# A Householder step with v's squared length on VectorE and three small products moved from GpSimd to ScalarE

## What was changed

The sign is no longer kept as a column of its own: VectorE gets `2|x|*[x1>=0]` and subtracts half of `2|x|`. The squared length of v is the square of v's first element plus SIG, on VectorE instead of by four ScalarE instructions; the dot and a product of the y column with the mask stand ahead of the reciprocal. The masked x column (XT4), the scaled column of A (SA1) and minus tau (mt) move from GpSimd to ScalarE; GpSimd makes a flag column LIVE in place of the last. A constant `below4` is added at the start, and the signs are rebuilt once after the steps.

```diff
@@ -140,7 +140,6 @@
         QT = sb("QT", N)
         VB = sb("VB", N)
         VR = [sb(f"VR{h}", N) for h in range(2)]
-        sgn = sb("sgn", N)
         snorm = sb("snorm", N)
         dead2 = sb("dead2", N)
         mt = sb("mt", N)
@@ -168,7 +167,7 @@
         buf = [[sb(f"buf{k}{h}", GW) for h in range(2)] for k in range(3)]
         feed = [sb(f"feed{h}", GW) for h in range(2)]
         wide = [sb(f"wide{h}", 2 * GW) for h in range(2)]
-        below, below2, delta = [feed[0][:, k * N:(k + 1) * N] for k in range(3)]
+        below, below2, delta, below4 = [feed[0][:, k * N:(k + 1) * N] for k in range(4)]
         V, VTn, NTn, G1 = [buf[2][0][:, k * N:(k + 1) * N] for k in range(4)]
         VT, VTnT, P1n = [buf[2][1][:, k * N:(k + 1) * N] for k in range(3)]
         XY = [buf[1][h][:, 0:2 * N] for h in range(2)]
@@ -226,8 +225,8 @@
         s_pe, s_ask = sem("tensor_done"), sem("tensor_asked")
         s_a, s_xc = sem("a_updated"), sem("x_column_ready")
         s_xr, s_yr, s_yc, s_pr = sem("x_row_done"), sem("y_row_done"), sem("y_column_done"), sem("p_row_done")
-        s_r, s_vrow, s_sum, s_den = sem("norm_done"), sem("x_row_copied"), sem("rest_squared"), sem("v_squared")
-        s_den0, s_s, s_vr1, s_flag, s_bs = sem("parts_squared"), sem("signed_norm"), sem("v_row_ready"), sem("flag_ready"), sem("mask_signed")
+        s_r, s_vrow, s_sum = sem("norm_done"), sem("x_row_copied"), sem("rest_squared")
+        s_live, s_s, s_vr1, s_flag, s_bs = sem("live_flag"), sem("signed_norm"), sem("v_row_ready"), sem("flag_ready"), sem("mask_signed")
         s_sa1, s_mt, s_scaled = sem("a_column_scaled"), sem("minus_tau_ready"), sem("v_scaled")
         s_v, s_rec, s_xt = sem("v_column_ready"), sem("tau_ready"), sem("x_masked")
         s_act, s_acta = sem("act_done"), sem("act_asked")
@@ -265,8 +264,8 @@
 
 
         RS, CS, DG, T0, DEG, DEG1, DC, DC1, POS, POS1, _, _, SQ, SQ1, DI, DI1, NT, NT1 = range(18)
-        NRM2, TWOS, DEN, IR2, TAU, N1, KAP, YN, MK, VP, Q = range(20, 31)
-        MTV, SA1, PC, XT4, BS, SIG, ABS1, V1SQ = range(8)
+        NRM2, TWOS, DEN, IR2, TAU, N1, YB, YN, XTT, VP, Q = range(20, 31)
+        MTV, SA1, PC, XT4, BS, SIG, W2S, XMS, LIVE = range(9)
 
         def cw(j):
             return colw[:, j:j + 1]
@@ -382,12 +381,15 @@
             gp.memset(mt[:, :], 0.0).then_inc(s_const, 1)
             gp.memset(below, 1.0).then_inc(s_const, 1)
             gp.memset(below2, 2.0).then_inc(s_const, 1)
+            gp.memset(below4, 4.0).then_inc(s_const, 1)
             gp.memset(delta, 0.0).then_inc(s_const, 1)
             gp.memset(wide[0][:, :], 0.0).then_inc(s_const, 1)
-            pool.wait_ge(s_const, 16)
+            pool.wait_ge(s_const, 17)
             gp.affine_select(out=below, in_=below, compare_op=ALU.is_ge, fill=0.0, base=0,
                              pattern=[[-1, N]], channel_multiplier=1).then_inc(s_const, 1)
             gp.affine_select(out=below2, in_=below2, compare_op=ALU.is_ge, fill=0.0, base=0,
+                             pattern=[[-1, N]], channel_multiplier=1).then_inc(s_const, 1)
+            gp.affine_select(out=below4, in_=below4, compare_op=ALU.is_ge, fill=0.0, base=0,
                              pattern=[[-1, N]], channel_multiplier=1).then_inc(s_const, 1)
             gp.affine_select(out=delta, in_=delta, compare_op=ALU.not_equal, fill=NUDGE, base=0,
                              pattern=[[-1, N]], channel_multiplier=1).then_inc(s_const, 1)
@@ -404,19 +406,14 @@
                                  pattern=[[2 * n, pairs], [0, n]], channel_multiplier=-1).then_inc(wy["masked"], 1)
 
             for k in range(N - 2):
-                if k < N - 3:
-                    pool.wait_ge(s_xc, k + 1)
-                    gp.tensor_scalar(cw(XT4), XC, below2[:, k + 2:k + 3], 2.0, ALU.mult, ALU.mult).then_inc(s_xt, 1)
                 pool.wait_ge(s_sum, k + 1)
                 gp.tensor_scalar(dead2[:, k:k + 1], cw(SIG), TINY, 2.0, ALU.is_le, ALU.mult).then_inc(s_flag, 1)
                 pool.wait_ge(s_flag, k + 1)
                 gp.tensor_scalar(cw(BS), dead2[:, k:k + 1], -1.0, below2[:, k + 2:k + 3], ALU.add, ALU.mult
                                  ).then_inc(s_bs, 1)
-                pool.wait_ge(s_s, k + 1)
-                pool.wait_ge(s_a, k + 1)
-                gp.tensor_scalar(cw(SA1), A[:, k + 1:k + 2], snorm[:, k:k + 1], None, ALU.mult).then_inc(s_sa1, 1)
-                pool.wait_ge(s_rec, k + 1)
-                gp.tensor_scalar(mt[:, k:k + 1], dead2[:, k:k + 1], -2.0, sc(TAU), ALU.add, ALU.mult).then_inc(s_mt, 1)
+                if k:
+                    pool.wait_ge(s_mt, k)
+                gp.tensor_scalar(cw(LIVE), dead2[:, k:k + 1], -2.0, None, ALU.add).then_inc(s_live, 1)
 
             pool.wait_ge(s_mt, N - 2)
             gp.tensor_tensor(VTn, V, mt[:, :], ALU.mult).then_inc(wy["scaled"], 1)
@@ -496,7 +493,7 @@
                 for b in range(p * nb, (p + 1) * nb if p < UNIT_PAIRS - 2 else (p + 1) * nb - 2 * TPG):
                     normalise(b)
 
-        CONSTS = 19
+        CONSTS = 21
 
 
         @block.vector
@@ -614,33 +611,39 @@
             for k in range(N - 2):
                 J = slice(k + 1, N)
                 row = VR[k % 2]
-                x1, s, g = row[:, k + 1:k + 2], snorm[:, k:k + 1], sgn[:, k:k + 1]
+                x1, s = row[:, k + 1:k + 2], snorm[:, k:k + 1]
 
                 dve.wait_ge(s_vrow, k + 1)
-                need(did(v.tensor_scalar(g, x1, 0.0, 0.5, ALU.is_ge, ALU.subtract)))
                 dve.wait_ge(s_r, k + 1)
-                v.tensor_tensor(s, sc(TWOS), g, ALU.mult).then_inc(s_s, 1)
+                w2 = did(v.scalar_tensor_tensor(out=cw(W2S), in0=x1, scalar=0.0, in1=sc(TWOS),
+                                                op0=ALU.is_ge, op1=ALU.mult))
+                xm = did(axpy(cw(XMS), sc(TWOS), -0.5, x1))
+                need(w2)
+                axpy(s, sc(TWOS), -0.5, cw(W2S)).then_inc(s_s, 1)
+                need(xm)
+                v.tensor_tensor(x1, cw(XMS), cw(W2S), ALU.add).then_inc(s_vr1, 1)
                 dve.wait_ge(s_s, k + 1)
                 axpy(V[:, k:k + 1], unit_cols[:, k + 1:k + 2], s, XC).then_inc(s_v, 1)
-                v.tensor_tensor(x1, x1, s, ALU.add).then_inc(s_vr1, 1)
-                dve.wait_ge(s_den, k + 1)
-                v.reciprocal(sm[:, IR2:IR2 + 2], sm[:, TWOS:TWOS + 2]).then_inc(s_rec, 1)
                 dve.wait_ge(s_vr1, k + 1)
+                dve.wait_ge(s_sum, k + 1)
+                den = did(axpy(sc(DEN), x1, x1, cw(SIG)))
                 dve.wait_ge(s_yr, k + 1)
                 n1 = did(dot(sc(N1), bank[0][:, J], row[:, J], scr[:, J]))
+                if k < N - 3:
+                    dve.wait_ge(s_yc, k + 1)
+                    dve.wait_ge(s_bs, k + 1)
+                    yb = did(v.tensor_tensor(sc(YB), bank[2][:, 0:1], cw(BS), ALU.mult))
+                need(den)
+                v.reciprocal(sm[:, IR2:IR2 + 2], sm[:, TWOS:TWOS + 2]).then_inc(s_rec, 1)
                 dve.wait_ge(s_rec, k + 1)
                 if k < N - 3:
-                    dve.wait_ge(s_bs, k + 1)
-                    mk = did(v.tensor_tensor(sc(MK), cw(BS), sc(IR2), ALU.mult))
+                    dve.wait_ge(s_xt, k + 1)
+                    xtt = did(v.tensor_scalar(sc(XTT), cw(XT4), sc(TAU), sc(IR2), ALU.mult, ALU.mult))
+                    need(yb)
+                    need(did(axpy(sc(YN), sc(YB), sc(IR2), delta[:, k + 2:k + 3])))
                     need(n1)
-                    kap = did(v.scalar_tensor_tensor(out=sc(KAP), in0=sc(N1), scalar=sc(TAU), in1=sc(IR2),
-                                                     op0=ALU.mult, op1=ALU.mult))
-                    need(mk)
-                    dve.wait_ge(s_yc, k + 1)
-                    need(did(axpy(sc(YN), bank[2][:, 0:1], sc(MK), delta[:, k + 2:k + 3])))
-                    need(kap)
-                    dve.wait_ge(s_xt, k + 1)
-                    axpy(XC, cw(XT4), sc(KAP), sc(YN)).then_inc(s_xc, 1)
+                    need(xtt)
+                    axpy(XC, sc(XTT), sc(N1), sc(YN)).then_inc(s_xc, 1)
                 dve.wait_ge(s_yc, k + 1)
                 dve.wait_ge(s_sa1, k + 1)
                 pc = did(v.tensor_tensor(cw(PC), bank[2][:, 0:1], cw(SA1), ALU.add))
@@ -663,7 +666,8 @@
 
             link(v.scalar_tensor_tensor(out=off[:, 1:N - 1], in0=dead2[:, 0:N - 2], scalar=-1.0,
                                         in1=snorm[:, 0:N - 2], op0=ALU.add, op1=ALU.mult))
-            did(v.scalar_tensor_tensor(out=off[:, 2:N - 1], in0=off[:, 2:N - 1], scalar=2.0, in1=sgn[:, 0:N - 3],
+            link(v.tensor_scalar(WB[:, 0:N - 3], snorm[:, 0:N - 3], 0.0, 0.5, ALU.is_ge, ALU.subtract))
+            did(v.scalar_tensor_tensor(out=off[:, 2:N - 1], in0=off[:, 2:N - 1], scalar=2.0, in1=WB[:, 0:N - 3],
                                        op0=ALU.mult, op1=ALU.mult))
             did(v.tensor_copy(off[:, N - 1:N], bank[0][:, 2 * N - 1:2 * N]))
```

(16 more changed lines are left out.)

## What the kernel has to compute

```python
L_norm = d_inv_sqrt[:, None] * (jnp.diag(deg) - A) * d_inv_sqrt[None, :]
_, U = jnp.linalg.eigh(L_norm)
agg = jnp.einsum('mn,bnd->bmd', U.T, features)
h = jax.nn.relu(agg @ W1 + b1)
return jnp.einsum('nm,bmd->bnd', U, h @ W2 + b2)
```

## Baseline

| what | value |
|---|---|
| median of 3 runs | 1345.01 us (1343.86 to 1345.22) |
| the profiled execution's own time | 1345.2 us |
| its span in the trace | 1343.4 us |
| TensorE / VectorE / ScalarE / GpSimd busy | 1036.9 / 972.0 / 663.0 / 235.7 us |
| chain that ended last | TensorE 47%, VectorE 34%, ScalarE 12% |
| stretch 120 to 180 us: TensorE / VectorE / ScalarE / GpSimd busy | 46.07 / 47.92 / 32.26 / 25.18 us |
| granted TensorE clock in that stretch | 1.00 |

### One profiled run, no edit

The page is one execution under the profiler, slowest core; times in us unless marked ns, Lnnn a source line. Parts: engine busy times, 40 slices in busy tenths (PEclk is TensorE's granted clock), DMA queues, the critical chain, the costliest instruction groups (busy, mean ns, idle before and its releaser), DMA issues.

```text
span 1343.4 us, 19604 instructions
## 1 busy us (share of the span) xinstructions
PE 1036.9 (77%) x4529; PEld 764.5 (57%) x4529; DVE 972.0 (72%) x4755; ACT 663.0 (49%) x2099; POOL 235.7 (18%) x793
## 2 busy tenths in 40 slices
PE   5777777777783676830179799599899999999996
PEld 3656666666661323620056599467784444667885
DVE  6777787787789999999848755556664445455776
ACT  4555555555564796500034444111578655565555
POOL 5434444444410000000000000000000000000186
PEclk9999999999997898855579899699899999999998
DMA  5000000000000000010000000000000000000013
GB/s 152 1 1 1 1 1 1 1 1 2 1 1 1 1 1 0 1 63 1 0 1 0 0 1 0 0 0 0 1 0 0 1 0 0 1 0 1 0 36 90
DMA packets 11666, 12.40 MB, mean 9 GB/s; under 512 B 688, under 2 KB 9136, under 8 KB 11312
## 3 DMA queue, kind: packets, MB, share of 16 engines
q1 hardware_dynamic: 11568, 11.37, 2.8%
HBM read 7.17 MB, written 4.19 MB: 8 GB/s over the span
## 4 chain that ended last, share of the span: by engine, by line
PE 47%; DVE 34%; ACT 12%; issue 5%; DVEq 1%; POOL 0%; ACTq 0%; POOLq 0%
PE bank L1727 12%; PE bank L1735 8%; PE bank L1407 7%; DVE whh_sb L540 6%; DVE sg L702 3%; ACT colw L1138 3%; ACT sm L1141 3%; DVE sg L705 2%; PE bank L1627 2%; DVE RT L540 2%; ACT VR L1132 2%; PE bank L1593 2%; PE bank L1604 2%; PE bank L1638 2%; ACT OT L1350 2%
## 5 line engine op out<-in xcount | busy, mean ns | idle before, releaser
L1407 PE MATMUL bank<-RT 128*128 128x128 f32 (+62 forms) x504 | 173.7, 443 | 88.5 <-DVE RT L540 77.5
L1727 PE MATMUL bank<-H,wih_sb 128*128 128x256 f32 (+2 forms) x624 | 203.0, 474 | 2.1 <-ACT OT L1350 2.1
L1407 PEld LDWEIGHTS bank<-RT 128*128 128x128 f32 x504 | 126.2, 311 | 136.4 <-DVE RT L540 134.3
L1350 ACT ACTIVATE OT<-bank,bsum 128x256 f32<-128x256 f32 (+2 forms) x312 | 150.5, 565 | 92.9 <-PE bank L1735 78.0
L1727 PEld LDWEIGHTS bank<-H,wih_sb 128*128 128x128 f32 x624 | 117.3, 190 | 79.2 <-issue 49.0
L478 POOL TENSOR_TENSOR lnt<-stx 128x16 f32<-128x16 f32 x3 | 1.0, 338 | 713.8 <-DVE stx L1054 713.8
L1735 PE MATMUL bank<-OT,whh_sb 128*128 128x256 f32 (+2 forms) x384 | 113.8, 439 | 3.7 <-DVE OT L1043 3.7
L540 DVE SCALAR_TENSOR_TENSOR whh_sb<-sg,noff,wih_sb 128x15 f32<-128x15 f32 x504 | 95.1, 230 | 0.4
L1735 PEld LDWEIGHTS bank<-OT,whh_sb 128*128 128x128 f32 x384 | 72.0, 190 | 39.1 <-issue 13.6
L1407 PE MATMUL bank<-RT,buf 128*128 128x127 f32 (+62 forms) x252 | 84.5, 433 | 1.2 <-DVE buf L540 0.4
L1143 ACT ACTIVATE colw<-buf,mt 128x1 f32<-128x1 f32 x126 | 37.2, 295 | 81.1 <-POOL mt L419 81.1
(11 more groups left out here) (448 smaller groups left out, 2528.8 us busy)
## 6 DMA issues: line engine op xcount, KB each, us to landing
out<-X SPq DMA_DIRECT2D x16, 256.0 KB, 2.6
wih_sb<-wih SPq DMA_DIRECT2D x1, 1024.0 KB, 4.8
whh_sb<-whh SPq DMA_DIRECT2D x1, 1024.0 KB, 7.5
mat<-mats SPq DMA_DIRECT2D x1, 704.0 KB, 4.4
adj_sb<-adj SPq DMA_DIRECT2D x1, 64.0 KB, 1.8
adjT_sb<-adj_t SPq DMA_DIRECT2D x1, 64.0 KB, 2.1
X<-x SPq DMA_DIRECT2D x4, 0.5 KB, 10.2
col<-cols SPq DMA_DIRECT2D x1, 23.0 KB, 1.8
```

The source lines that it names most:

```text
L1350: ins = a.activation(cut(to, w), cut(gate_bank(w, h, j), w), GATE_FN[j], bias=bsum[:, 4 * (w - 1) + j:4 * (w - 1) + j + 1])
L1407: return t.matmul(dst, column.to_broadcast([N, N]), sel, start=True, stop=True)
L1727: ins = t.matmul(cut(gate_bank(w, h, j), w), wih_sb[:, w - 1, j * D:(j + 1) * D], x_in, start=(w < SKIPS or i == 0 or j in (0, 2)), stop=( ...
```

## Timing with the edit

The edit cost 0.91% of the run time.

| | before | after |
|---|---|---|
| median | 1345.12 us (4 runs, 1343.86 to 1345.84) | 1357.21 us (4 runs, 1355.86 to 1358.8) |
| span of the profiled execution | 1343.4 us | 1357.0 us |
| x-row copies, first to last | 11.9 to 380.2: 368.3 us | 12.3 to 392.1: 379.8 us |
| per step (over 125) | 2.95 us | 3.04 us |

The ratio is 1.0091, 95% interval 1.0074 to 1.0109: slower by 12.1 us. The two profiled executions differ by 13.6 us, of which the 126 steps account for 11.5. First the profile's page after: busy time by engine, and the chain that ended last. VectorE is up by 26.4 us, ScalarE by 27.8 us, GpSimd down by 68.2 us; VectorE's share of the chain went from 34% to 41%, ScalarE's from 12% to 6%.

A forecast was written before the change was run, and what follows sets the result against it. The prediction took one dependent chain in the 126 tridiagonalisation steps (2.95 us each) as the bound, no engine full. A mean 0.10 us saved over 125 intervals gives 12 us: 1333 us, range 1323 to 1342.

The forecast's parts named there:

- forecast gain of 12 us: Over the 126 tridiagonalisation steps: a mean saving of 0.10 us a step, 125 x 0.10 = 12 us.
- Which chain sets the pace: Within a tridiagonalisation step one dependent chain, through the reciprocal to the new x column, sets the pace; no engine is full.
- The part ahead of the reciprocal: On VectorE: longer sign hand-off, length, dot and y product added; reciprocal starts near 73.18, about 0.04 us later.
- The part behind the reciprocal: Only YN stands between reciprocal and x column: column near 73.73 instead of 73.93, 0.20 us saved in the step shown.
- Short rows near break-even because of the update of A and minus tau: In shorter rows the loop A, y column, product, reciprocal, minus tau, scaled v, A holds the saving back, close to break-even.
- The way to a slower time: Added hand-offs make the loop over A's update about 0.05 us longer than today's step: 1351 us; chance of slower 0.08.

## Looking back

### Why the prediction was wrong

The prediction was 1333 us and faster; the kernel took 1357.21 us against 1345.12 before.

The main cause: the change put the masked y product (the y column times a mask) ahead of the reciprocal in VectorE's queue, and that product needs a mask column that GpSimd makes from this step's sum of squares. In the three steps read the product starts 0.10 to 0.11 us after the mask ends, and the reciprocal comes behind it. With the mask built once at the start (the flag for dead columns left out of it) and the order as changed, the kernel took 1345.55 us, 11.7 us less and level with the kernel before. With the product alone moved behind the reciprocal it took 1338.75 us, 18.5 us less. With the reciprocal ahead of both dot and product it took 1341.67 us, and with the mask built at the start on top of that 1341.57: off the reciprocal's path the mask costs next to nothing.

That wait is 11.7 of the 24.2 us between forecast and measurement. Without it the forecast gain of 12 us would still be missing. Averaged over the first 124 steps of each trace, the reciprocal starts 1.05 us after the square root starts in the kernel before, 1.28 in the changed kernel and 1.19 with the mask built at the start. From the reciprocal to the x column it is 0.77, 0.63 and 0.63 us. So what was saved behind the reciprocal (0.14 us a step) went into the dot, the product and the new hand-offs ahead of it (0.14), and the wait for the mask (0.09) came on top.

The Trainium skill, "DVE: scalar operands, raw-bit mode, write accounting and state across instructions", section "Flops that outlive an instruction", says that VectorE's queue is one in-order queue. The trace agrees: the reciprocal started behind the product by 0.07 to 0.08 us in each step read, though nothing it needs comes from it.

Point by point:

- *Which chain sets the pace.* The loop held: from the x spread (the TensorE product that opens a step) over the reciprocal to the x column. In the three steps read the next x spread starts 0.05 us after the x column ends, and 11.5 of the 13.6 us between the two profiled executions lie in the 126 steps. But inside the loop the path now went through GpSimd's mask, which the forecast did not have in it.
- *The part ahead of the reciprocal, forecast 0.04 us later.* This step failed. With 108 columns in the dot it was 0.19 us later, in a middle step 0.24. The forecast let the product start when VectorE came to it and when the y column was there, near 73.11 in the trace before, and left out the product's third input. That trace already had the mask ending at 72.95 + 0.26 = 73.21, later than that; it did not matter before, because the mask was first used behind the reciprocal, at 73.42. The other part is the spacing on VectorE: from the end of the signed norm s (73.41 + 0.16 = 73.57) to the dot's accumulator read (74.06), with which the product could start at the earliest, it took 0.49 us, where the forecast had 0.37 from s to the product. The sign hand-off was not short: from the end of the square root (72.94 + 0.17 = 73.11) to the end of s it took 0.46 us against 0.50.
- *The part behind the reciprocal, forecast to shrink by about 0.24 us.* The direction was right, the size not: with 108 columns it shrank by 0.16 us (0.79 to 0.63). The forecast had only one instruction there ahead of the column, the one that forms YN, the scaled y product that goes into it. The product of the masked x column with the two reciprocals stands in the queue too, takes 0.27 us and starts 0.19 us before YN (74.40, 74.59), so YN started 0.38 us after the reciprocal, not 0.30.
- *Short rows near break-even because of the update of A and minus tau.* This named the wrong loop. Short rows did lose most (2.72 to 2.87 us), but by the same wait: the product could start with the dot's accumulator read, and started 0.07 us later with 108 columns (74.06, 74.13), 0.11 with 63 (213.37, 213.48) and 0.16 with 11 (367.08, 367.24), since a longer dot hides more of the mask. With the three products put back on GpSimd the kernel took 1356.90 us, no change.
- *The way to a slower time.* The forecast named 1351 us for added hand-offs in the loop over the update of A; what happened was 0.23 us more ahead of the reciprocal, on the loop over the x column.

Moving the length back does not help: with it on ScalarE again and the rest as changed the kernel took 1360.60 us, and there the view of waits shows the product waiting for GpSimd's mask 89 times, 17.0 us in all. That does not clear the length on VectorE altogether. Back on ScalarE it puts one instruction (Abs) ahead of the sum of squares that the mask needs; on VectorE it goes with a longer mask, 313 ns (median) against 267. What the length's place is worth with the mask out of the way, no run shows. In the changed kernel itself the wait does not show: between the end of the mask (213.37 in the step with 63 columns) and the product (213.48) VectorE is still reading the dot's accumulator (213.37 to 213.46), and from 20 to 390 us the view of waits has no line of VectorE waiting for GpSimd.

### What to carry to other kernels

When an instruction is moved forward in an in-order queue, list every input it waits for and read each one's end from the trace before, not only those that looked late in the old place; what stands behind it inherits the latest. Put an instruction that needs another engine's late result behind the one that sets the pace, where its wait overlaps with that one's latency: here that one move was worth 18.5 us, more than the 12 us that the whole change was expected to bring. A wait that ends about when the engine finishes a previous instruction need not show in the list of waits, as here, where it was worth 11.7 us; so compare start times with the ends of the inputs instead of trusting the list of waits alone.

### What the runs showed of the hardware that was not expected

- The same GpSimd instruction for the mask took 313 ns (median of 126) after and 265 ns before, on equal 128 x 1 columns. With the length of v back on ScalarE it took 267 ns, with the three products back on GpSimd 307; so the longer time goes with the length on VectorE. With 108 columns, where the length started just ahead of the mask (73.74, 73.76), the mask took 0.27 us; with 63 and with 11, where it started just behind (213.10 after 213.06, 366.87 after 366.80), 0.31 and 0.34. Why, no run shows.
- A tensor_scalar with two per-partition scalars took 272 ns (median of 125) on one column, against 157 ns for the reciprocal of two columns.
- An instruction of VectorE may start together with the accumulator read of the one before (both at 72.52 with the mask built at the start), so there it did not wait for the read to end.
